# A four-layer graph network: edges sorted by destination alone, permuted by TensorE, and source means added from pairs of tiles

## Chip, cores and metric

The kernel runs on one core of a Trainium2 chip. The metric is the device time of one execution in microseconds (us). Before the change it is 3293.04 us, the median of 3 runs (3286.85 to 3298.67).

## The reference, cut to what matters

There are N = 10000 nodes with D = 512 features, and E = 5000 edges, each with a source `src`, a destination `dst` and an attribute row of 512 features. Four layers follow one another. Each takes `h = relu(layernorm(x))` and adds its result to `x`. All is float32.

```
agg = segment_sum(h[src], dst)                        # layer 0, GIN
u   = relu(batch_norm((h + agg) @ W1 + b1)); x += h + relu(batch_norm(u @ W2 + b2))
norm = dis[src] * dis[dst];  dis = 1/sqrt(deg)        # layer 1, two GCN convolutions with self loops
out  = segment_sum((h @ W)[src] * norm, dst) + b
out[dst] += products of 16 segments of h[src] and edge_attr along 64 paths     # layer 2
h_out = segment_mean(h[src] - edge_attr, dst)         # layer 3, messages in both directions
h_in  = segment_mean(h[dst] - edge_attr, src)
z = concat(h @ WS.T + WS_b, h_out @ WO.T + WO_b + h_in @ WI.T + WI_b) @ mlp_w.T + mlp_b
x += where(z >= 0, z, prelu_a * z)
```

Sums over edges are needed by destination in all layers and by source in the last one only.

## The kernel before

The edges are padded to 5120 and lie in ET = 40 tiles of 128, ten groups of GT = 4 tiles. The program is a row of stages, each a block of five instruction streams (SP issues plain loads and stores, POOL the indirect transfers that gather or scatter 128 rows by an index column, and TensorE (PE), VectorE (DVE), ScalarE (ACT) compute). A block ends when all its streams have ended. The streams wait for one another on semaphores, in an order that is written out by hand; nothing is scheduled by a planner.

**Sorting.** `sort_edges` sorts the edges twice by counting, by destination (q = 0) and by source (q = 1). A key is split into its high part (80 values) and its low part (128). DVE makes one-hot tables `hot_hi` and `hot_lo` of both parts (L349, L352) and, from the key row that is broadcast to all partitions (`krow_i`), a table `hit` of edges by high part (L358, L359). PE counts the edges of each key and tile with them (L312, L313), and ACT copies the counts out. DVE turns them into running counts by a scan (L390), counts ties in an edge's own tile (L395), and makes the tables of degrees, means and segment ends (L397 to L414). Then PE picks for each edge its row of running counts (L449), and DVE picks the column (L421): that less the ties is the edge's place.

**Placing and folding.** `place_edges_and_fold` scatters 40 packed records (place, key, other end, edge number) of the destination order to `smeta` in DRAM through POOL (`scatter_edges`, L475). Beside it PE folds the weights of the last layer into three matrices: it turns `mlp_w` (32 transposes, L528), makes 12 products of 48 matmuls (L537) and one constant row of 8 matmuls (L541). Such an f32 matmul is two instructions in the trace.

**Indexing.** `index_edges(q)` loads the sorted records back from DRAM and makes, for each tile, a matrix `same` with a one where two edges of the tile have one key: DVE spreads the keys on a diagonal (L647), PE broadcasts them (L690), DVE compares (L651). It makes the list `node` of rows to which a tile's sums go (where a key's run goes on in the same tile, a row aside), and the lists for the runs that a tile's border cuts. q = 0 is indexed ahead of the first layer (`ginseg`, L950 is its first gather), q = 1 between `batch_norm_coefficients` "bn2" and `gin_out`. The 40 scatters of q = 1 stand at the start of POOL's stream in `gin_down`, followed by 80 fetches of degrees; the means' factors of q = 1 are fetched by 40 transfers in `gin_out`.

**Messages.** `sum_messages` handles twenty groups, ten by destination and then ten by source. For a group POOL gathers x rows of the other end (L1945) and, in the source half, the attribute rows too (L1950); in the destination half SP loads them from `attr_sorted`. DVE and ACT normalise and subtract into `z`. PE multiplies `z` by `same`, which sums the rows of equal key and turns them (L2083), and multiplies by the folded weights (L154 to L156). DVE or ACT copies the result to `out` (ACT L2047 in the source half), and POOL scatters it to `sides` four groups later: plain writes in the destination half, additions in the source half (L1962). SP keeps the last row of each tile, and at the end two further additions bring the sums of the cut runs (`add_cut_sum`, L875). `last_layer` follows.

Of the kernel before, what the change touches and what calls it, by code (L numbers as in the profile page):

```python
# [162 lines left out]
def make_tables(nc, ctx):  # L163
# [12 lines left out]
    t.last = [sb(f"last{q}", [P, NB], I32) for q in range(2)]  # L176
    t.dis = sb("dis", [P, NB], F32)
    t.pack = sb("pack", [P, 2, ET, 5], I32)
    t.other = [sb(f"other{q}", [P, ET], I32) for q in range(2)]
    t.eid = [sb(f"eid{q}", [P, ET], I32) for q in range(2)]  # L180
    t.key = [sb(f"key{q}", [P, ET], I32) for q in range(2)]
    t.etab = [sb(f"etab{q}", [P, ET, TAB], I32) for q in range(2)]
    t.share = [sb(f"share{q}", [P, ET], F32) for q in range(2)]
    t.node = [sb(f"node{q}", [P, ET], I32) for q in range(2)]
    t.cut_node = [sb(f"cut_node{q}", [ET, 1], I32) for q in range(2)]
    t.dis_other = sb("dis_other", [P, ET], F32)
    t.cut_rows = [sb(f"cut_rows{q}", [ET, 1], I32) for q in range(2)]
    t.cut_dest = [sb(f"cut_dest{q}", [ET, 1], I32) for q in range(2)]
    t.cut_same = [sb(f"cut_same{q}", [ET, ET], F32) for q in range(2)]
# [4 lines left out]
    t.smeta = [dram(f"smeta{q}", [EP + 1, 4], I32) for q in range(2)]  # L194

# [15 lines left out]
def sort_edges(nc, t, src, dst):  # L211

    keys = (dst, src)
    with ExitStack() as ctx:
        ctx.enter_context(nc.cleanup_on_exit())
        def sb(name, shape, dt=F32):
            return ctx.enter_context(nc.sbuf_tensor(name, shape, dt))

        ktile = sb("ktile", [ET, 2, P], I32)
        ktile_f = sb("ktile_f", [ET, 2, P])  # L220
        kcol = sb("kcol", [P, 2, ET])
        kcol_i = sb("kcol_i", [P, 2, ET], I32)
        hi_i = sb("hi_i", [P, 2, ET], I32)
        lo_i = sb("lo_i", [P, 2, ET], I32)
        hi_f = sb("hi_f", [P, 2, ET])
        lo_f = sb("lo_f", [P, 2, ET])
        eid_f = sb("eid_f", [P, ET])
        krow_i = sb("krow_i", [P, 2, EP], I32)
        hrow_i = sb("hrow_i", [NB, 2, EP], I32)
        hit = hrow_i[:].bitcast(F32)  # L230
        later = sb("later", [P, P])
        before = sb("before", [NB, NB])
        hot_hi = sb("hot_hi", [P, 2, ET, NB], BF16)
        hot_lo = sb("hot_lo", [P, 2, ET, P], BF16)
        unit = sb("unit", [P, 2], BF16)
        count = sb("count", [NB, 2, P, ET])
        rowsum, offset = sb("rowsum", [NB, 2]), sb("offset", [NB, 2])
        total = sb("total", [NB, 2, P])
        endf = sb("endf", [NB, 2, P])
        lastf = sb("lastf", [NB, 2, P])  # L240
        some = sb("some", [NB, 2, P])
        disf = sb("disf", [NB, P])
        tabs = sb("tabs", [NB, P, TAB], I32)
        zeros = sb("zeros", [P, D])
        tie_scratch, scratch = sb("tie_scratch", [P, 8, P]), sb("scratch", [P, 8, P])
        upto = sb("upto", [P, 2, ET])
        tie = sb("tie", [P, 2, ET])
        rank = sb("rank", [P, 2, ET])
        pack = t.pack
        psum = [ctx.enter_context(nc.psum_tensor(f"sort_ps{i}", [P, 512], F32)) for i in range(8)]  # L250

        def sem(name):
            return nc.alloc_semaphore(name)


        padded, loaded, rows_loaded, made = sem("padded"), sem("loaded"), sem("rows_loaded"), sem("made")
        step, turned, zstored = sem("sort_step"), sem("turned"), sem("zstored")
        evacuated, counted, row_counted, fenced = sem("evacuated"), sem("counted"), sem("row_counted"), sem("fenced")
        with nc.Block() as block:
            @block.sync  # L260
            def _(sp):
                sp.wait_ge(padded, 1)
                full = E // P
                for q in range(2):
                    sp.dma_start(ktile[0:full, q, :], keys[q][0:full * P].rearrange("(t p) -> t p", p=P)).then_inc(loaded, 16)
                    sp.dma_start(ktile[full:ET, q, 0:E - full * P], keys[q][full * P:E].rearrange("(t p) -> t p", t=1)).then_inc(loaded, 16)
                sp.wait_ge(padded, 2)
                for q in range(2):
                    sp.dma_start(krow_i[:, q, 0:E], keys[q].rearrange("(o e) -> o e", o=1).to_broadcast([P, E])).then_inc(rows_loaded, 16)
                sp.wait_ge(made, 1)  # L270
                for q, table in enumerate((t.seg_in,)):
                    sp.dma_start(table[ZROW:TROWS, :], zeros[0:TROWS - ZROW, :]).then_inc(zstored, 16)
                sp.wait_ge(zstored, 16)

            @block.gpsimd
            def _(pl):
                nc.gpsimd.memset(ktile[:], PADKEY).then_inc(padded, 1)
                nc.gpsimd.memset(krow_i[:, :, E:EP], PADKEY).then_inc(padded, 1)
                nc.gpsimd.memset(zeros[:], 0.0).then_inc(made, 1)
                nc.gpsimd.memset(t.ident[:], 1.0)  # L280
                nc.gpsimd.memset(t.ones[:], 1.0)
                nc.gpsimd.memset(later[:], 1.0)
                nc.gpsimd.memset(before[:], 1.0)
                nc.gpsimd.memset(unit[:, 0:1], 0.0)
                nc.gpsimd.memset(unit[:, 1:2], 1.0)
                nc.gpsimd.memset(t.eps[:], LN_EPS)
                nc.gpsimd.iota(t.rowiota[:], pattern=[[1, P]], base=0, channel_multiplier=0, allow_small_or_imprecise_dtypes=True)
# [4 lines left out]

                nc.gpsimd.affine_select(out=later[:], in_=later[:], compare_op=ALU.is_gt, fill=0.0, base=0, pattern=[[1, P]], channel_multiplier=-1)
                nc.gpsimd.affine_select(out=before[:], in_=before[:], compare_op=ALU.is_gt, fill=0.0, base=0, pattern=[[1, NB]], channel_multiplier=-1).then_inc(made, 1)

            @block.tensor
            def _(pe):
                pe.wait_ge(made, 3)
                pe.wait_ge(step, 1)
                for q in range(2):  # L300
                    mm = nc.tensor.transpose(psum[q][:, 0:ET], ktile_f[:, q, :], t.ident[0:ET, 0:ET])
                mm.then_inc(turned, 1)
                pe.sem_inc(evacuated, 4)
                for q in range(2):
                    pe.wait_ge(step, 10 + 2 * q)
                    nc.tensor.matmul(psum[6][0:NB, q:q + 1], hot_hi[:, q, 0, :], unit[:, 0:1], start=True, stop=False)
                    with pe.Fori(0, ET // 8) as i:
                        for b in range(2):
                            pe.wait_ge(evacuated, 10 * q + 2 * i + b + 3)
                            for j in range(4):  # L310
                                tile = DS(8 * i + 4 * b + j, 1)
                                nc.tensor.matmul(psum[6][0:NB, q:q + 1], hot_hi[:, q, tile, :].rearrange("p o n -> p (o n)"), unit[:, 1:2], start=False, stop=False)  # L312
                                mm = nc.tensor.matmul(psum[2 + 2 * q + b][0:NB, j * P:(j + 1) * P], hot_hi[:, q, tile, :].rearrange("p o n -> p (o n)"),  # L313
                                                      hot_lo[:, q, tile, :].rearrange("p o n -> p (o n)"), start=True, stop=True)
                            mm.then_inc(counted, 1)
                    nc.tensor.matmul(psum[6][0:NB, q:q + 1], hot_hi[:, q, 0, :], unit[:, 0:1], start=False, stop=True).then_inc(row_counted, 1)

            @block.scalar
            def _(a):
                for q in range(2):  # L320
                    with a.Fori(0, ET // 8) as i:
                        for b in range(2):
                            a.wait_ge(counted, 10 * q + 2 * i + b + 1)
                            a.sem_inc(fenced, 1)
                            nc.scalar.copy(count[:, q, :, DS(8 * i + 4 * b, 4)], psum[2 + 2 * q + b][0:NB, :].rearrange("p (t n) -> p n t", n=P)).then_inc(evacuated, 1)

            @block.vector
            def _(v):
# [6 lines left out]

                v.wait_ge(padded, 1)
                v.wait_ge(loaded, 64)
                link(nc.vector.tensor_copy(ktile_f[:], ktile[:]))
                v.wait_ge(turned, 1)
                for q in range(2):  # L340
                    link(nc.vector.tensor_copy(kcol[:, q, :], psum[q][:, 0:ET]))
                link(nc.vector.tensor_copy(kcol_i[:], kcol[:]))
# [5 lines left out]
                for q in range(2):  # L348
                    link(nc.vector.tensor_tensor(  # L349
                        hot_hi[:, q], t.rowiota[:, 0:NB].rearrange("p (o n) -> p o n", o=1).to_broadcast([P, ET, NB]),  # L350
                        hi_f[:, q, :].rearrange("p (t o) -> p t o", o=1).to_broadcast([P, ET, NB]), ALU.is_equal))
                    link(nc.vector.tensor_tensor(  # L352
                        hot_lo[:, q], t.rowiota[:, :].rearrange("p (o n) -> p o n", o=1).to_broadcast([P, ET, P]),
                        lo_f[:, q, :].rearrange("p (t o) -> p t o", o=1).to_broadcast([P, ET, P]), ALU.is_equal))
                v.wait_ge(padded, 2)
                v.wait_ge(rows_loaded, 32)
                for q in range(2):
# [335 lines left out]

def tile_done(g, k):

# [1680 lines left out]
```

## Time and profile before

| what | us |
|---|---|
| median of 3 runs | 3293.04 (3286.85 to 3298.67) |
| the profiled execution | 3283.56 |
| its span in the trace | 3281.7 |
| sorting, to the next block | 0 to 154 |
| placing and folding | 154 to 221 |
| indexing of q = 0, to the first gather of ginseg | 221 to 249.65 |
| indexing of q = 1, to gin_out | 1331 to 1359 |
| messages | 2659 to 3006 |
| last layer | 3006 to 3282 |

Busy in the whole span: PE 2563.3 us (78%), DVE 1984.2 (60%), ACT 1217.0 (37%), POOL 1057.5 (32%). Times in the trace are counted from the span's start. A row of the timeline gives the start, the duration, the engine, the line, the operation with output and inputs, and in brackets how long the engine was idle before it and what released it. A duration can overlap that of the next instruction on its engine, so that the distance of two starts is the price of one.

### The profile page before, as it was taken

What the parts mean: (1) busy time and instruction counts of PE and PEld (TensorE: products, weight loads), DVE (VectorE), ACT (ScalarE), POOL (GpSimd) and SP (SyncE); (2) the same over time, 40 slices, a digit from 0 to 9 for tenths busy, and PEclk for the clock granted to TensorE, in tenths of its full rate; (3) what the DMA queues carried; (4) which work ended last, traced back from release to release, by engine and by line L of the source; (5) the groups of instructions that cost most, each with busy time, mean ns of one, the idle gap of its engine ahead of it and who ended that gap; (6) DMA issues with size and microseconds to landing.
All of it is one profiled execution on the core that took longest, in us unless ns stands there. A gap on an engine that the chain in (4) does not pass through costs nothing. (4 is left out here: it accounts for less than half of the span.)

```text
span 3281.7 us, 38585 instructions
## 1 busy us (share of the span) xinstructions
PE 2563.3 (78%) x11435; PEld 2008.9 (61%) x11435; DVE 1984.2 (60%) x4567; ACT 1217.0 (37%) x2012; POOL 1057.5 (32%) x1059
## 2 busy tenths in 40 slices
PE   4485599999499999333559975999488839996999
PEld 3432488888488888233147762878355528884887
DVE  7624456655454444588558860777476547663897
ACT  2016244444243343266535542111122113453554
POOL 0044211110465000310422224322563325773444
PEclk9997799999799999655779997999698869997999
DMA  1127554553676664487767748899655346787674
GB/s 64 42 68 235 182 188 167 190 168 132 221 236 232 242 236 161 152 312 277 237 236 233 232 137 287 308 311 306 226 145 132 53 157 211 214 176 164 231 252 166
DMA packets 279784, 649.74 MB, mean 198 GB/s; under 512 B 52536, under 2 KB 55687, under 8 KB 266434
## 3 DMA queue, kind: packets, MB, share of 16 engines
q1 hardware_dynamic: 172576, 346.27, 30.1%
q0 software_dynamic: 66272, 178.92, 20.9%
q10 hardware_dynamic: 40800, 122.89, 9.7%
q8 instruction: 67, 1.10, 0.1%
q14 instruction: 69, 0.57, 0.1%
HBM read 383.81 MB, written 264.18 MB: 197 GB/s over the span
## 5 line engine op out<-in xcount | busy, mean ns | idle before, releaser
L154 PE MATMUL down_ps<-down_zh,down_wl 128*128 128x512 f32 (+1 forms) x640 | 250.5, 391 | 42.5 <-DVE down_zl L1364 42.5
L154 PE MATMUL gcn_rps<-gcn_wh,gcn_al 128*128 128x512 f32 x632 | 250.6, 396 | 10.3 <-DVE gcn_al L1594 10.2
L154 PE MATMUL up_yps<-up_ah,up_wl 128*128 128x512 f32 (+1 forms) x640 | 251.1, 392 | 1.4 <-DVE up_al L1105 1.4
L156 PE MATMUL down_ps<-down_zh,down_wh 128*128 128x512 f32 (+1 forms) x640 | 250.3, 391 | 0.0
L155 PE MATMUL down_ps<-down_zl,down_wh 128*128 128x512 f32 (+1 forms) x640 | 250.3, 391 | 0.0
L156 PE MATMUL up_yps<-up_ah,up_wh 128*128 128x512 f32 (+1 forms) x640 | 248.4, 388 | 0.0
L156 PE MATMUL gcn_rps<-gcn_wh,gcn_ah 128*128 128x512 f32 x632 | 246.5, 390 | 0.0
L155 PE MATMUL gcn_rps<-gcn_wl,gcn_ah 128*128 128x512 f32 x632 | 246.3, 390 | 0.0
L155 PE MATMUL up_yps<-up_al,up_wh 128*128 128x512 f32 (+1 forms) x640 | 246.2, 385 | 0.0
L1357 DVE CAST down_zh<-down_z 128x512 fp32r<-128x512 f32 (+1 forms) x160 | 71.6, 447 | 243.7 <-PE down_ps L156 222.0
L1878 PE MATMUL path_total<-path_term,ident 128*128 128x256 f32 x640 | 151.4, 398 | 59.9 <-DVE path_term L1818 59.5
L1110 DVE BATCH_NORM_STATS2 stats<-up_y 128x512 f32 (+2 forms) x160 | 105.3, 677 | 152.0 <-ACT up_y L1154 152.0
L1642 ACT CAST gcn_ah<-gcn_tps 128x512 fp32r<-128x512 f32 x158 | 84.0, 596 | 282.2 <-PE gcn_tps L1675 281.8
L1878 PEld LDWEIGHTS path_total<-path_term,ident 128*128 128x128 f32 x640 | 124.5, 199 | 87.6 <-issue 69.8
L1470 PE MATMUL out_ps<-ident,out_u 128*128 128x128 f32 x316 | 71.7, 420 | 132.6 <-ACT out_u L1441 132.6
L1563 POOL DMA_INDIRECT gcn_agg<-seg_a,gcn_index x158 | 151.4, 958 | 67.8 <-issue 36.0
L154 PEld LDWEIGHTS down_ps<-down_zh,down_wl 128*128 128x128 f32 x640 | 120.7, 189 | 70.7 <-issue 42.6
L1154 ACT ACTIVATE up_y<-up_yps,up_bias 128x512 f32<-128x512 f32 (+1 forms) x160 | 104.0, 673 | 158.6 <-PE up_yps L156 149.5
L2187 POOL TENSOR_TENSOR last_out<-last_x,last_side 128x512 f32<-128x512 f32 x79 | 102.2, 1294 | 176.5 <-DVE last_side L2240 176.5
L1334 ACT ACTIVATE down_y<-down_ps,down_bias 128x512 f32<-128x512 f32 (+1 forms) x80 | 53.3, 679 | 261.1 <-PE down_ps L156 260.6
L1470 PEld LDWEIGHTS out_ps<-ident,out_u 128*128 128x128 f32 x316 | 64.4, 226 | 139.7 <-issue 80.8
L1818 DVE SCALAR_TENSOR_TENSOR path_term<-path_h,path_coef,path_attr 128x256 f32 x320 | 131.5, 480 | 28.6 <-PE path_total L1878 19.7
(368 smaller groups left out, 6691.3 us busy)
## 6 DMA issues: line engine op xcount, KB each, us to landing
y<-up_y ACTq DMA_DIRECT2D x38, 1024.0 KB, 3.9
down_z<-y SPq DMA_DIRECT2D x19, 2048.0 KB
sides<-down_const SPq DMA_DIRECT2D x20, 1024.0 KB
seg_a<-gcnseg_out SPq DMA_DIRECT2D x20, 1024.0 KB, 6.1
up_x<-in_x SPq DMA_DIRECT2D x19, 1024.0 KB, 5.6
y<-down_y ACTq DMA_DIRECT2D x19, 1024.0 KB, 4.5
out_x<-in_x SPq DMA_DIRECT2D x19, 1024.0 KB, 8.1
out_u<-y SPq DMA_DIRECT2D x19, 1024.0 KB, 10.4
```

What stands on the lines that cost most here:

```text
L154: nc.tensor.matmul(out, wl, ah, start=first, stop=False)
L155: nc.tensor.matmul(out, wh, al, start=False, stop=False)
L156: return nc.tensor.matmul(out, wh, ah, start=False, stop=last)
L1110: nc.vector.bn_stats(stats[:, m, DS(g, 1), :].rearrange("p o s -> p (o s)"), y[:, m, 0:(TAIL if tail else GR)]).then_inc(measured, 1)
L1154: nc.scalar.activation(y[:, m, 0:cols], y_ps[m % 4][:, 0:cols], ACT.Identity, bias=bias[:, 0, m:m + 1]).then_inc(biased, 1)
L1357: nc.vector.tensor_copy(zh[:, m, 0:cols], z[:, par, m, 0:cols]).then_inc(halved, 1)
L1470: mm = nc.tensor.transpose(psum[4 * par + k][:, c, :], u[:, slot, c, k * P:(k + 1) * P], t.ident[:])
L1563: nc.gpsimd.indirect_dma_start(out=agg[:, par, k, :], out_offset=None, in_=t.seg_in, in_offset=bass.IndirectOffsetOnAxis(ap=index[:, par, ...
L1642: nc.scalar.copy(ah[:, par, k], turn_ps[k][:]).then_inc(halved, 1)
L1818: nc.vector.scalar_tensor_tensor(term[:, done % TERMS, :].rearrange("p (t k) -> p t k", k=EXT), h[:, first_col:first_col + BT, DS(one, EXT ...
L1878: nc.tensor.matmul(total[:, DS(at[n % 4], BT * EXT)], t.ident[:], term[:, done % TERMS, :], start=False, stop=False).then_inc(accumulated, 1)
L2187: nc.gpsimd.tensor_tensor(out[:, par, k, :], x[:, slot, k, :], side[:, slot, k, :], ALU.add).then_inc(finished, 1)
```

## The change

The sorting, placing, folding and the indexing of q = 0 become one block, and the edges are sorted by destination alone. The three payload values (key, other end, edge number) no longer go through DRAM: one-hot tables of the place's low part (`at_lo`) and of its high part, multiplied by a value (`values`), go into 40 accumulating matmuls that leave the sorted columns in PSUM. PE's stream is: turn the keys, turn `mlp_w`, count, fold, pick, arrange, spread. In the source half of the messages the edges stay in destination order. `index_sources` (in the place of `index_edges(1)`) makes `same[1]` for equal sources in a tile and `same_next` for equal sources in the two tiles of a pair; an edge whose source stands again later in the pair sends its row aside. It also counts the sources for the means' factors, into `share_tab`. The x rows of that half are those of the edge's own key, and its attributes are loaded by SP from `attr_sorted`. A tile's sum may now share a node with any other pair's, so that each pair of additions waits until all additions before it have landed.

```diff
-        sort_edges(nc, t, src, dst)
-        place_edges_and_fold(nc, t, wo_w, wi_w, ws_w, mlp_w, wo_b, wi_b, ws_b, mlp_b)
-        index_edges(nc, t, 0)
+        sort_edges(nc, t, src, dst, wo_w, wi_w, ws_w, mlp_w, wo_b, wi_b, ws_b, mlp_b)
...
-            index_edges(nc, t, 1)
+            index_sources(nc, t, src)
             gin_out(nc, t, x, coef2)
```

In `sort_edges`, PE's stream from the counting on, and DVE's around the arranging:

```diff
+                pe.wait_ge(hot, 2)
+                for tile in range(ET):
...
+                    nc.tensor.matmul(psum[4][0:NB, 0:1], hot_hi[:, tile, :], unit[:], start=tile == 0, stop=tile == ET - 1)
+                    mm = nc.tensor.matmul(psum[1 + four % 2][0:NB, j * P:(j + 1) * P], hot_hi[:, tile, :], hot_lo[:, tile, :], start=True, stop=True)
...
+                pe.wait_ge(mlp_copied, 2 * DC)
+                for i in range(3 * DC):
+                    n, c = i // DC, i % DC
+                    if c == 0:
+                        pe.wait_ge(w_loaded[n], 16)
+                    if i >= 3:
+                        pe.wait_ge(taken, i - 2)
+                    for j in range(DC):
+                        mm = nc.tensor.matmul(bank(i)[:], weights[:, n % 2, j, c * P:(c + 1) * P], mlp_t[:, (DC if n else 0) + j, :], start=j == 0, stop=j == DC - 1)
+                    mm.then_inc(produced, 1)
...
+                pe.wait_ge(scanned, 1)
+                for four in range(ET // 4):
...
+                        mm = nc.tensor.matmul(psum[four % 4][:, j * P:(j + 1) * P], hit[:, tile * P:(tile + 1) * P], count[:, :, tile], start=True, stop=True)
+                    mm.then_inc(picked, 1)
+
+                pe.wait_ge(taken, 3 * DC)
+                for tile in range(ET):
+                    if tile % 10 == 0:
+                        pe.wait_ge(placed, tile // 10 + 1)
+                    mm = nc.tensor.matmul(psum[6][:, 0:3 * ET], at_lo[:, tile, :], values[:, :, tile, :], start=tile == 0, stop=tile == ET - 1)
+                mm.then_inc(arranged, 1)
...
+                link(nc.vector.tensor_tensor(at_hi[:], t.rowiota[:, 0:ET].rearrange("p (o n) -> p o n", o=1).to_broadcast([P, ET, ET]),
+                                             place_hi_f[:].rearrange("p (t o) -> p t o", o=1).to_broadcast([P, ET, ET]), ALU.is_equal))
+                for c in range(3):
+                    ins = nc.vector.tensor_tensor(values[:, c], at_hi[:], payload[:, c].rearrange("p (t o) -> p t o", o=1).to_broadcast([P, ET, ET]), ALU.mult)
+                link(ins)
+                for ten in range(ET // 10):
...
+                    nc.vector.tensor_tensor(at_lo[:, tiles], t.rowiota[:, :].rearrange("p (o n) -> p o n", o=1).to_broadcast([P, 10, P]),
+                                            place_lo_f[:, tiles].rearrange("p (t o) -> p t o", o=1).to_broadcast([P, 10, P]), ALU.is_equal).then_inc(placed, 1)
...
+                v.wait_ge(arranged, 1)
+                nc.vector.tensor_copy(keyx[:, 0:ET], psum[6][:, 0:ET]).then_inc(keyed, 1)
+                nc.vector.tensor_copy(t.other[0][:], psum[6][:, ET:2 * ET])
+                nc.vector.tensor_copy(t.eid[0][:], psum[6][:, 2 * ET:3 * ET])
```

`index_sources`, the turn of four tiles on DVE and what follows; PE sums `masked` and `back` over their rows (6 small matmuls a turn) to know the edges that go aside:

```diff
+                        nc.vector.tensor_tensor(diag[:, four % 2], t.ident[:].rearrange("p (o n) -> p o n", o=1).to_broadcast([P, 4, P]), keys_of(4 * four, 4), ALU.mult).then_inc(diagd, 1)
...
+                        link(nc.vector.tensor_tensor(t.same[1][:, 4 * one:4 * one + 4, :], rows, keys_of(4 * one, 4), ALU.is_equal))
+                        nc.vector.tensor_tensor(t.same_next[:, 2 * one:2 * one + 2, :], rows[:, 1::2], keys_of(4 * one, 2, 2), ALU.is_equal)
+                        nc.vector.tensor_tensor(back[:, par], rows[:, 0::2], keys_of(4 * one + 1, 2, 2), ALU.is_equal)
+                        nc.vector.tensor_tensor(masked[:, par], t.same[1][:, 4 * one:4 * one + 4, :], over[:].rearrange("p (o n) -> p o n", o=1).to_broadcast([P, 4, P]), ALU.mult).then_inc(same_made, 1)
...
+                pe.wait_ge(hot, 2)
+                for tile in range(ET):
+                    mm = nc.tensor.matmul(psum[3][0:NB, 0:P], hot_hi[:, tile, :], hot_lo[:, tile, :], start=tile == 0, stop=tile == ET - 1)
+                mm.then_inc(counted, 1)
```

`sum_messages`:

```diff
+                def add_pair(g, k):
...
+                    wait_copied(pl, g, k + 1)
+                    if first + k:
+                        pl.wait_ge(added, 16 * (first + k))
+                    for tile in (first + k, first + k + 1):
+                        nc.gpsimd.indirect_dma_start(out=table, out_offset=bass.IndirectOffsetOnAxis(ap=t.node[1][:, tile:tile + 1], axis=0),
+                                                     in_=out[:, g % 2, tile - first, :], in_offset=None, compute_op=ALU.add).then_inc(added, 16)
...
                     for k in range(GT):
...
+                        if g < ALL:
+                            gather(g, k)
+                        if BEHIND <= g < EG + BEHIND:
+                            place(g - BEHIND, k)
+                        elif g >= EG + BEHIND and k % 2:
+                            add_pair(g - BEHIND, k - 1)
+                pl.wait_ge(added, 16 * ET)
+                add_cut_sum(nc, pl, t, cut, table)
...
+                        if g >= EG + 2:
+                            a.wait_ge(added, 64 * (g - 1 - EG))
...
+                            if paired:
+                                mm = nc.tensor.matmul(turn_ps[k][:, c, :], z[:, par, k - 1, c * P:(c + 1) * P], across[:, par, k // 2, :], start=False, stop=True)
```

`BEHIND` is 4. In `gin_down` POOL starts with the 80 fetches (`fetch_degrees`), without the 40 scatters; in `gin_out` 40 fetches of one number each (`fetch_source_shares`) take the place of 40 of a record of eight.

## Rows read from the trace of the kernel before

**Rows 1.** Groups by line, 0 to 153 us: count, busy us, mean ns, idle before.

```profile
L395 DVE SCALAR_TENSOR_TENSOR tie_scratch<-krow_i,kcol,later 128x128 f32<-128x128 f32 x80 | 28.1, 351 | 5.4 <-DVE tie_scratch L395 3.4 <-DVE count L390 0.5 <-issue 0.4
...
L390 DVE TENSOR_TENSOR_SCAN count<-ones,offset,count 80x5120 f32<-80x5120 f32 x2 | 21.8, 10880 | 0.1
...
L313 PEld LDWEIGHTS sort_ps<-hot_lo,hot_hi 128*80 x80 | 11.3, 141 | 0.1
...
L352 DVE TENSOR_TENSOR hot_lo<-rowiota,lo_f 128x5120 bf16<-128x5120 f32 x2 | 11.0, 5492 | 0.1
```

**Rows 2.** Timeline of the sorting, DVE and PE.

```profile
104.95 0.40 DVE L397 COPY endf<-count 80x256 f32<-80x256 f32 x1
...
114.96 0.29 DVE L421 SCALAR_TENSOR_TENSOR scratch<-sort_ps,hot_lo 128x128 f32<-128x128 f32 x1 [0.47 <-DVE tabs L414]
...
117.58 6.71 PE L449 MATMUL sort_ps<-count,hrow_i 80*128 80x128 f32 x26
```

**Rows 3.** Groups by line, 154 to 222 us.

```profile
L537 PE MATMUL fold_ps<-fold_mlp_t,fold_w 128*128 128x512 f32 x96 | 41.5, 593 | 0.7 <-ACT fold_mlp_t L548 0.7
...
L541 PE MATMUL fold_ps<-fold_mlp_t,fold_wide 128*128 128x512 f32 x16 | 7.0, 592 | 0.0
L528 PE MATMUL fold_ps<-ident,fold_mlp 128*128 128x128 f32 x32 | 6.4, 392 | 13.8 <-DMA fold_mlp<-in_L_gnn_mlp_w 13.8
```

**Rows 4.** Timeline of the indexing of q = 0, DVE and POOL.

```profile
226.36 1.29 DVE L647 TENSOR_TENSOR diag<-ident,keyf 128x512 f32<-128x512 f32 x2
...
242.05 0.18 DVE L652 COPY other<-meta 128x40 int32<-128x40 int32 x1
...
249.65 0.96 POOL L950 DMA_INDIRECT ginseg_x<-in_x,other  x1 [19.23 <-DVEq L751]
```

**Rows 5.** Timeline at both ends of the indexing of q = 1.

```profile
1331.21 0.37 SPq L614 DMA_DIRECT2D meta<-smeta  x1
...
1358.79 0.40 SPq L67 DMA_DIRECT2D out_x<-in_x  x1
```

**Rows 6.** Timeline of the source half: POOL's additions, PE's sums of two groups.

```profile
2857.66 1.63 POOL L1962 DMA_INDIRECT sides<-msg_out,node  x1 [0.30 <-issue]
...
2890.50 3.73 PE L2083 MATMUL msg_tps<-msg_same,msg_z 128*128 128x128 f32 x32
...
2904.97 1.27 PE L2083 MATMUL msg_tps<-msg_same,msg_z 128*128 128x128 f32 x10
```

**Rows 7.** Windows: busy us of PE, PEld, DVE, ACT, POOL; granted clock, DMA share, GB/s.

```profile
48.00:72.00 24.00, 1.36 (x6) 1.28 (x7) 22.53 (x7) 1.28 (x1) 0.00 (x0) 1.00 0.00 0
...
163.00:222.00 59.00, 54.62 (x144) 27.25 (x144) 1.67 (x4) 11.60 (x20) 32.94 (x38) 1.00 0.29 99
222.00:250.00 28.00, 13.85 (x22) 4.14 (x22) 17.31 (x46) 0.62 (x1) 1.33 (x2) 0.70 0.21 6
...
2880.00:2910.00 30.00, 30.00 (x166) 26.03 (x166) 18.12 (x45) 17.27 (x30) 23.90 (x21) 1.00 0.85 178
```

**Rows 8.** Timeline of the end of the messages, POOL and SP.

```profile
2988.21 1.55 POOL L1962 DMA_INDIRECT sides<-msg_out,node  x1 [1.16 <-ACT msg_out L2047]
2993.71 1.44 POOL L875 DMA_INDIRECT sides<-msg_cut_ends,cut_node  x1 [3.94 <-DMA sides<-msg_out,node]
2997.47 1.43 POOL L875 DMA_INDIRECT sides<-msg_cut_ends,cut_node  x1 [2.33 <-DMA sides<-msg_cut_ends,cut_node]
...
3006.27 0.37 SPq L2154 DMA_DIRECT2D last_rest<-in_L_gnn_prelu_a  x1
```

**Rows 9.** Transfers: issues, KB each, median us from issue to landing.

```profile
krow_i<-in_dst SPq DMA_DIRECT2D x1, 2500.0 KB, 8.7
...
tab<-tabs SPq DMA_DIRECT2D x1, 320.0 KB, 2.6
...
x<-path_h,node POOLq DMA_INDIRECT x40, 6.9
...
sides<-msg_out,node POOLq DMA_INDIRECT x27, 5.3
```

More of the change, by code:

```diff
@@ L223, in sort_edges @@
[L223 to L242, printed above, removed]
+        kcol_i, hi_i, lo_i = (sb(n, [P, ET], I32) for n in ("kcol_i", "hi_i", "lo_i"))
+        hi_f, lo_f, eid_f = (sb(n, [P, ET]) for n in ("hi_f", "lo_f", "eid_f"))
@@ L298, in _ @@
                 pe.wait_ge(made, 3)
-                pe.wait_ge(step, 1)
+                pe.wait_ge(cast, 1)
                 for q in range(2):
-                    mm = nc.tensor.transpose(psum[q][:, 0:ET], ktile_f[:, q, :], t.ident[0:ET, 0:ET])
+                    mm = nc.tensor.transpose(psum[0][:, q * ET:(q + 1) * ET], ktile_f[:, q, :], t.ident[0:ET, 0:ET])
                 mm.then_inc(turned, 1)
[L303 to L316, printed above, removed]
@@ new lines, in _ @@
+                for four in range(ET // 4):
+                    pe.wait_ge(diagd, four + 1)
+                    if four >= 2:
+                        pe.wait_ge(same_made, four - 1)
+                    nc.tensor.matmul(psum[four % 2][:], t.ones[:], diag[:, four % 2].rearrange("p a b -> p (a b)"), start=True, stop=True).then_inc(spread, 1)
+                pe.wait_ge(ended, 2)
+                nc.tensor.matmul(psum[7][0:ET, 0:ET], t.ones[0:ET, 0:ET], diag_end[:], start=True, stop=True).then_inc(end_spread, 1)
@@ L327, in _ @@
+                a.wait_ge(squared, 1)
+                nc.scalar.activation(disf[:], total[:], ACT.Sqrt, bias=t.ones[0:NB, 0:1]).then_inc(squared, 1)
             @block.vector
@@ new lines, in _ @@
+                pe.wait_ge(made, 2)
+                for four in range(ET // 4):
+                    pe.wait_ge(diagd, four + 1)
+                    if four >= 2:
+                        pe.wait_ge(same_made, four - 1)
+                    nc.tensor.matmul(psum[four % 2][:], t.ones[:], diag[:, four % 2].rearrange("p a b -> p (a b)"), start=True, stop=True).then_inc(spread, 1)
+                    if four:
+                        drop(four - 1, pe)
+                drop(ET // 4 - 1, pe)
+                pe.wait_ge(cast, 1)
@@ new lines, in _, with fetch_degrees @@
+                link(nc.vector.tensor_scalar(share[:], psum[3][0:NB, 0:P], 1.0, None, ALU.max))
+                nc.vector.reciprocal(share[:], share[:]).then_inc(shared, 1)
+def fetch_degrees(nc, pl, t, fetched, listed):
+    for index in (t.other[0], t.key[0]):
+        for tile in range(ET):
+            nc.gpsimd.indirect_dma_start(out=t.etab[:, tile, :], out_offset=None, in_=t.tab,
+                                         in_offset=bass.IndirectOffsetOnAxis(ap=index[:, tile:tile + 1], axis=0)).then_inc(fetched, 16)
+        if index is t.other[0]:
+            pl.wait_ge(fetched, 16 * ET)
+            nc.gpsimd.tensor_copy(t.dis_other[:], t.etab[:, :, 2].bitcast(F32)).then_inc(listed, 1)
+            pl.wait_ge(listed, 1)
+    pl.wait_ge(fetched, 32 * ET)
+    nc.gpsimd.tensor_copy(t.share[0][:], t.etab[:, :, 4].bitcast(F32)).then_inc(listed, 1)
```

714 lines of the change are left out of this document (346 added, 368 removed).

## The prediction

> **What bounds the kernel now.** I read the windows view first, to know the stages; then the groups by line of those that the diff rewrites; then timeline, transfers and waits at their borders. The kernel is a row of stages with a fence between each pair, so a stage's length goes into the total one for one. Three places change.
>
> The head, up to the first gather of ginseg. No engine bounds it throughout. To 154 it is VectorE's chain for both keys: one-hot tables, scans, ties, then picks that TensorE feeds [rows 1, 2]. From 154 to 221 it is TensorE's fold, transposes of 6.4 us, 96 product instructions in 41.5 and 16 in 7.0 [rows 3], with POOL's 40 scatters beside them. From 221 to the first gather at 249.65 VectorE indexes again [rows 4].
>
> The second index: meta load at 1331.21, gin_out's first at 1358.79 [rows 5]: 27.6 us in which nothing else runs.
>
> The message stage. TensorE is busy for all of 30.00 us while POOL is busy for 23.90 and the DMA engines for 0.85 of the time [rows 7]: TensorE bounds it, but POOL and DMA follow close. Its end is a string of landings: last add 2988.21, two cut sums 2993.71 and 2997.47, next stage 3006.27 [rows 8].
>
> **Part 1, the head in one block.** The TensorE rows of the head ran at granted clock 1.00 [rows 7]. The new path, in us from the start:
> - One pair of one-hot tables, 8320 columns at L352's 5.49 for 5120 [rows 1], is 9; hrow and hit, 5120 columns each, cost no more than L352 apiece. VectorE is through with these by 28, and TensorE is later, so nothing here gates.
> - TensorE must first turn mlp_w. 2.5 MB of krow land 8.7 after their issue [rows 9], which comes within the first 3 us; 2 MB behind it at that rate, 7, land near 19. Transposes 6.4 [rows 3]: 26. Counting 40 tiles, two instructions each whose weight loads take 141 ns [rows 1], is 11: 37.
> - VectorE: 40 ties at 0.35 = 14.0 and one scan 10.9 [rows 1], from 37: 62. But TensorE's queue has the fold before the picks: 41.5 + 7.0 [rows 3] from 37.5, so picks start at 86. That costs the chain 24 us of VectorE idle, yet removes the whole fold stage.
> - 40 picks are 80 instructions at 0.26 (26 of them took 6.71 us [rows 2]) = 20.8: 107. Last pick, rank and five small of 0.2 each 2; at_hi and three values, 1600 columns each at L352's rate, 4 x 1.75 = 7; four at_lo, one L352 in all, 5.5 [rows 1]: 121.5, the first of them at 117.5. Tables for one key are half of the 9.6 that stand between 104.95 and the first pick at 114.96 [rows 2], with the smaller waits: 127.
> - The arranging, 80 instructions of 128x128 by 120 f32 columns, has no row. From below: 0.117 each (32 such with 128 columns in 3.73 us [rows 6]), which leaves it hidden behind at_lo and the tables: 127. From above: a pick's 0.26, 20.8 from 117.5: 138. A pick's operand strides over 160 bytes, the values lie in runs of 40 neighbours, which is nearer the lower row; I take 0.15, 12 us: 129.5.
> - Then index work without its loads: keyx and ends 2, diag and same 15.7 (226.36 to 242.05), and the 7.6 from there to the first gather, block change included [rows 4], plus table copies and bconst 1.2: first gather at 156. Bounds 148 (arranging hidden, 5 us less for loads that come earlier than taken) to 168 (138, and 3 us of slips).
>
> Gain 249.65 - 156 = 93 (82 to 102). The 40 scatters ran beside the fold and give little by themselves; what counts is that the fold now lies beside VectorE's ties and scan, and that one key is sorted.
>
> **Part 2, index_sources** takes the place of 27.6 us. It needs no loads at its start. Ten turns: diag and same 1.4 of the 1.57 that a turn took [rows 4], two of half that size 0.35 each, masked of the size of same 0.65: 2.7 each, 27. Then cast, transpose, five small: 2.5. hot_hi and hot_lo 9. Histogram, 40 at 0.14 = 5.6, or twice that at the lower clock, which the mean of 0.70 in the like work of 222 to 250 [rows 7] makes possible. Five small, max and reciprocal 2.3; store 2.6 (as the larger tab's [rows 9]); change 1. Sum with 2 for start: 52, against 27.6: loss 25 (21 to 30).
> gin_down loses 40 scatters and gin_out fetches 4 bytes for 32: both POOL streams end inside TensorE-bound stages of 200 us and more, so 0.
>
> **Part 3, source side of messages.** TensorE gains 16 instructions per group at 0.117: 1.9 on a period of 14.5 (the sums of two groups begin at 2890.50 and 2904.97 [rows 6]), in ten groups 19. POOL loses four of its twelve transfers a group, and the attributes come as one plain load. POOL gains a wait: a pair of adds starts only when all before have landed. Behind that wait in POOL's queue stand the gathers of the group four ahead; behind the landing stands ACT, whose copies reuse out two groups later. A pair's cycle C: first issue 1.9 (1.63 and 0.30 between two [rows 6]), then issue to landing of the second. Its price: median 5.3 in this stretch; 5.50 for the lone last add, 2988.21 to 2993.71; 6.9 in the path stage [rows 8, 9]. I take 5.5, the row of the same transfer with nothing queued: C = 7.4, two pairs 14.8 in a period of 16.4. Bounds 7.2 to 8.8. So TensorE still bounds. At the end the last pair waits for the one before (about +4), and one cut sum (3.76) goes: they cancel. Loss 19 (16 to 36).
> The row shows 5.5 us for an add of 256 KB. The Trainium skill, "DMA: Bandwidth & Descriptors", section "Anatomy of one DMA", gives about 2.0 us fixed, most of it the receipt of the write, plus bytes over 436 GB/s: 2.6 for an add, an estimate, and C = 4.5. It speaks against chaining landings, yet by its figure the chain would stay far from TensorE's period, and the sum would be lower only by the 3 us of one landing at the end; the trace's 5.5 disagrees and decides.
>
> **Sum.** -93 + 25 + 19 = -49. The profiled execution took 3283.56 (span 3281.7 and 1.9 around it), 9.5 below the median of the runs, below the fastest of them. So 3235 in a profile, and 3293 - 49 = **3244** as a median.
>
> **Rivals.**
> 1. The chain of adds becomes the bound. The first pair can start at 2857.66 [rows 6], twenty follow: the next stage starts at 2857.7 + 20C + 8.8, a loss of 20C - 140; above C = 7.9 that exceeds TensorE's 19. For it: DMA engines 0.85 busy, landings of 6.9 in the path stage. Against: 5.3 measured here under the same load. At C = 8.8 the loss is 36: 3261; to C = 9.5, 50: 3275.
> 2. The other side: the same chain, with C above 10.4, eats 93 - 25 = 68; above 10.9 the kernel is slower by 0.3%. At 11.5 it gives 3315. No row shows a landing of 9; but no row shows adds that wait for each other with gathers between them.
> 3. The head shrinks more: arranging hidden, no slips, index_sources 21: -102 + 21 + 16 = -65: 3228.
> 4. The fold runs at the lower level. TensorE idles up to 18 us before it, and in 222 to 250 the granted clock fell to 0.70 behind sparse work. Fold, picks and counting, 80 us, would take 80 more: -49 + 80 = +31: 3324; half of it, 3284. Against: 1.00 through 48 to 72 with TensorE busy 1.36 of 24 us, and in the fold after 13.8 idle ones [rows 3, 7].
> The Trainium skill, "TensorE: Matmul & The Clock Gate", section "HAM oscillation", says that idle gaps put the clock back to 1.2 GHz; by that the fold of before would have started slow, and the trace does not agree.
> 5. The change doesn't do what it says: something else holds the first gather (a weight load, const_row's store). The store follows bconst, 2 us before the index's end, and takes 2: at most 5 us. Loads before 30 are far from the fold's end.
>
> **How the numbers follow.** Chances: forecast 0.56, with its own range 3232 to 3257; rival 1 0.17; rival 2 0.06; rival 3 0.14; rival 4 0.04; rival 5 0.03. A measurement of this kernel can tell some 0.3%, 10 us, from no change. Faster takes the forecast and rivals 1, 3 and 5, 0.90, less 0.02 for the far edge of rival 1: 0.88. Same: that edge, 0.02 of rival 2 (C of 10.0 to 10.9) and 0.02 of rival 4: 0.06. Slower: the other 0.04 and 0.02: 0.06. The range leaves out rivals 2 and 4 and the far edges of 1 and 3: 3215 to 3276; the lower edge takes 13 us off rival 3, since executions differ by 12.
>
> **What would show it.** First ginseg gather at 148 to 168; picks' start right behind the last fold product near 86, VectorE idle before them; arranging near 0.2 or less per instruction; granted clock 1.00 to 130. bn2's end to gin_out's first load 52. In the message stage a period near 16.4 with TensorE full, and pairs of adds 7.4 apart when POOL is behind; next stage 19 later after its start. Wrong it would be if pairs are over 8 apart, if the fold or the picks run at half clock, or if the arranging costs more than a pick.

## The result, and the profile after

The changed kernel takes 3238.87 us, the median of 4 runs (3235.76 to 3253.10); the kernel before took 3291.47 beside it. The ratio is 0.9852, with a 95% interval of 0.9821 to 0.9883: 1.5% faster, 52.6 us by the medians, where 49 were forecast. A second measurement of the same code on another chip (below) gave 0.9841 (0.9824 to 0.9859).

The profiled execution has a span of 3237.8 us, 43.9 less than before. The stages, each from its first load or gather to that of the next, in both traces:

| stage | before | after | forecast |
|---|---|---|---|
| head, to the first gather of ginseg | 249.7 | 146.1 (-103.6) | -93 |
| indexing ahead of gin_out | 27.6 | 45.5 (+17.9) | +25 |
| messages | 348.0 | 379.4 (+31.4) | +19 |
| second GCN convolution | 294.2 | 306.5 (+12.3) | 0 |
| all others together | 2362.2 | 2360.3 (-1.9) | 0 |

The three stages that the change touches give -54.3. The code of the second GCN convolution is the same. In the nine further profiled executions below, which leave it alone too, it took 298.5 to 306.4 (304.4 in the middle), a spread of 8 us by chance. All nine lie above the 294.2 of the one trace of before, by 4 to 12 us. One trace can't tell whether it was a short one or whether the change lengthens this stage, so that this row stays open. Three terms were each off by 7 to 12 us, in both directions, and the sum came out 4 off the medians.

The head after the change, TensorE and POOL in the timeline (it answers to [rows 2 to 4]):

```profile
17.06 5.73 PE L347 MATMUL sort_ps<-ident,sort_mlp 128*128 128x128 f32 x32 [12.55 <-DMA sort_mlp<-in_L_gnn_mlp_w]
...
28.93 0.31 PE L356 MATMUL sort_ps<-sort_hot_lo,sort_hot_hi 128*80 128x128 bf16 x1
...
29.86 43.91 PE L372 MATMUL sort_ps<-sort_mlp_t,sort_w 128*128 128x512 f32 x96
73.61 7.03 PE L377 MATMUL sort_ps<-sort_mlp_t,sort_wide 128*128 128x512 f32 x16
80.48 20.27 PE L386 MATMUL sort_ps<-sort_count,sort_hrow_i 80*128 80x128 f32 x80
111.91 11.48 PE L393 MATMUL sort_ps<-sort_hrow_i,sort_krow_i 128*128 128x120 f32 x80 [11.16 <-DVE sort_krow_i L500]
...
146.07 0.98 POOL L977 DMA_INDIRECT ginseg_x<-in_x,other  x1 [17.82 <-POOLq L214]
```

One reads the stream as forecast: transposes as soon as mlp_w has landed, counting, the fold without a gap, the picks right behind it at 80.48, then a wait for VectorE, then the arranging. What came earlier is the beginning: mlp_w at 17, and the counting of 40 tiles from 22.6 to 29.2, 0.16 for each.

The message stage in the timeline: TensorE's sums of two groups, three pairs of adds in the middle, then the end (it answers to [rows 6, 8]):

```profile
2785.06 1.27 PE L2114 MATMUL msg_tps<-msg_same,msg_z 128*128 128x128 f32 x10
...
2801.31 1.27 PE L2114 MATMUL msg_tps<-msg_same,msg_z 128*128 128x128 f32 x10
...
2885.53 1.55 POOL L1989 DMA_INDIRECT sides<-msg_out,node  x1 [4.17 <-DMA sides<-msg_out,node]
2887.39 1.56 POOL L1989 DMA_INDIRECT sides<-msg_out,node  x1 [0.30 <-issue]
2893.58 1.55 POOL L1989 DMA_INDIRECT sides<-msg_out,node  x1 [4.63 <-DMA sides<-msg_out,node]
2895.44 1.56 POOL L1989 DMA_INDIRECT sides<-msg_out,node  x1 [0.30 <-issue]
2901.60 1.55 POOL L1989 DMA_INDIRECT sides<-msg_out,node  x1 [4.60 <-DMA sides<-msg_out,node]
...
2920.82 0.69 ACT L2078 ACTIVATE msg_out<-msg_rps,share 128x512 f32<-128x512 f32 x1 [2.03 <-PE msg_rps L156]
...
2941.11 1.55 POOL L1989 DMA_INDIRECT sides<-msg_out,node  x1 [4.72 <-DMA sides<-msg_out,node]
2942.97 1.56 POOL L1989 DMA_INDIRECT sides<-msg_out,node  x1 [0.31 <-issue]
2948.47 1.46 POOL L902 DMA_INDIRECT sides<-msg_cut_ends,cut_node  x1 [3.93 <-DMA sides<-msg_out,node]
...
2959.15 0.35 SPq L2186 DMA_DIRECT2D last_rest<-in_L_gnn_prelu_a  x1
```

TensorE's period is 16.25, as forecast. But each pair of adds takes 8.0 us (2885.53, 2893.58, 2901.60), and the last row of ACT ends at 2921.5 while the last pair starts at 2941.11: 19.6 us late. The windows of that end (columns as in [rows 7]):

```profile
2890.00:2920.00 30.00, 30.00 (x158) 25.78 (x157) 7.84 (x12) 9.72 (x17) 11.89 (x8) 1.00 0.51 62
2920.00:2948.00 28.00, 1.74 (x6) 0.37 (x4) 0.00 (x0) 1.27 (x2) 10.25 (x7) 0.61 0.58 74
```

TensorE is full to 2920 and then has 28 us with nothing to do, while POOL issues pairs and waits. From 2800 to 2940 the view of waits has POOL waiting 46.9 us in 15 waits for adds to land.

Earlier in the stage some pairs stand further apart than 8.0. One of them, POOL and SP in the timeline:

```profile
2799.48 1.86 POOL L1989 DMA_INDIRECT sides<-msg_out,node  x1 [2.09 <-DMA sides<-msg_out,node]
2799.87 0.36 SPq L2142 DMA_DIRECT2D msg_attr<-attr_sorted  x1
2801.64 1.58 POOL L1989 DMA_INDIRECT sides<-msg_out,node  x1 [0.30 <-issue]
...
2810.00 1.63 POOL L1989 DMA_INDIRECT sides<-msg_out,node  x1 [4.18 <-ACT msg_out L2078]
```

Four of the twenty pairs take 9.3 to 10.6 us until the next (from 2780.71, 2799.48, 2817.91 and 2834.99), the others 7.4 to 8.4. Beside each of the four runs a load of 1 MB of attributes, issued by SP at 2783.62, 2799.87, 2816.12 and 2832.39, and by the view of transfers their second adds land 6.6 to 7.8 us after their issue (the row at 2810.00 names ACT, but the add of 2801.64 lands at 2809.2). The gathers of x stand between the short pairs of that time as well. A fifth load, at 2848.63, has no such pair. Two further traces of this chain below (the changed kernel again, and no sums across a pair) have four and five such long pairs, all begun before the last load had landed. No run leaves the loads out, so that this is read from what coincides.

### The profile page after: what moved, and what is told of

It is laid out like the page before. It is cut to its first block and busy times, and to the rows that moved or that the text cites. A ratio compares the mean times of both kernels' runs of the same rounds, so it can differ in the third digit from the quotient of the medians.

```text
span 3237.8 us, 37921 instructions
## 1 busy us (share of the span) xinstructions
PE 2556.9 (79%) x11615; PEld 2006.3 (62%) x11615; DVE 1953.3 (60%) x4430; ACT 1211.3 (37%) x2007; POOL 941.4 (29%) x941
## 3 DMA queue, kind: packets, MB, share of 16 engines
q1 hardware_dynamic: 157044, 353.76, 31.4%
```

## The experiments

The theories: **chain**, the pairs of adds, each waiting for all before it, bound the message stage at its end; **TensorE**, that of the prediction, in which only the added matmuls and one link at the end count. The first four kernels ran on one chip, beside 7 runs of the kernel before (median 3277.58). Message stages are counted from the first load of `const_row` to the first load of the last layer.

**The changed kernel again.** No edit.

> The changed kernel once more, as the yardstick of the others. Median 3239, within 8. The message stage (first load of the constant row to the first load of the last layer) 379 us, twenty pairs of adds 8.4 us apart. The second GCN convolution took 294.2 us in the trace of before and 306.5 in that of after, with the same code: if that is chance from one execution to the next, it is between these here; if the change did it, it is 306 again.

Median 3226.60 (3226.30 to 3233.79), ratio 0.9841. Messages 377.9, twenty pairs 8.3 us apart in the mean. The second GCN convolution took 298.8, where the first execution had 306.5: 7.7 us between two executions of one code, and neither as short as the 294.2 of before.

**Adds without waits.**

```diff
-                    if first + k:
-                        pl.wait_ge(added, 16 * (first + k))
...
-ap=t.node[1][:, tile:tile + 1]
+ap=t.node[0][:, tile:tile + 1]
```

`added` also became one semaphore for each half of `out`.

> The adds of the source half go to the rows listed for the destinations, which are all different, so that no add has to wait for another; the sums by source are left out that way, the transfers keep their number and size. Theory chain (the pairs of adds, 8.4 us each, bound the stage): TensorE's end at 2920 sets it, the last add lands about 2927 and the next stage begins near 2938 instead of 2959: 21 us less, 3218. Theory TensorE (the one of the prediction, the chain hidden but for its last link): 4 us less, 3235.

Median 3208.84 (3207.18 to 3213.73), 17.8 less than the changed kernel beside it; messages 360.9, 17.1 less than beside it and 18.5 less than in the first trace. The end of the stage in its timeline:

```profile
2909.39 0.69 ACT L2077 ACTIVATE msg_out<-msg_rps,share 128x512 f32<-128x512 f32 x1 [2.03 <-PE msg_rps L156]
...
2912.21 1.56 POOL L1987 DMA_INDIRECT sides<-msg_out,node  x1 [0.31 <-DMA sides<-msg_out,node]
2918.17 1.46 POOL L902 DMA_INDIRECT sides<-msg_cut_ends,cut_node  x1 [4.41 <-issue]
...
2928.56 0.35 SPq L2185 DMA_DIRECT2D last_rest<-in_L_gnn_prelu_a  x1
```

The last add starts 2 us behind the last copy. That copy ends 342 us behind the stage's start with the chain and without it, so that the chain holds up nothing of TensorE's, and all that it costs lies behind. The edit also sends the adds to other rows, but at the end they land after 5.2 us in the median, much as with the chain (4.9), so that the rows are not what helped. The chain theory's 21 was nearly met; TensorE's 4 was not.

**No sums across a pair.**

```diff
-                            if paired:
-                                mm = nc.tensor.matmul(turn_ps[k][:, c, :], z[:, par, k - 1, c * P:(c + 1) * P], across[:, par, k // 2, :], start=False, stop=True)
```

> The 16 matmul instructions per group that sum across a pair are left out (so are those sums), the chain of adds stays. Theory chain: only the chain's start moves, by about 2 us: 0 to 3 us less, 3237. Theory TensorE: 10 groups of 1.8 us less, 3221.

Median 3232.21 (3227.04 to 3238.30), ratio 0.9854; messages 381.0. A tenth less work of TensorE in this half, and nothing gained: TensorE is not what bounds the stage.

**Both edits.**

> Both at once: adds to different rows without waits, and no sums across a pair. Theory chain: 21 us for the chain and then, with TensorE the bound, 18 for the matmuls: 3200, message stage near 340. Theory TensorE: 4 and 18: 3217.

Median 3193.78 (3191.22 to 3194.17): 32.8 less than the changed kernel, messages 343.5. Without the chain the same matmuls are worth 17.4 us of the stage (360.9 less 343.5), with it nothing. Against the 348.0 of before, 343.5 also tells what the rest of the change gives there: 4.5 us, about the one cut sum less.

The next four ran on another chip (before 3286.36, median of 7).

**Half rows.** What a link costs: the adds see the table as rows of 256.

```diff
-nc.gpsimd.indirect_dma_start(out=table, ...
+nc.gpsimd.indirect_dma_start(out=table.rearrange("r (h d) -> (r h) d", h=2), ...
-in_=out[:, g % 2, tile - first, :]
+in_=out[:, g % 2, tile - first, 0:D // 2]
```

> Each add of the source half moves 128 rows of 256 numbers instead of 512, to other rows of the table (the second half of each sum is left out); number, order and waits of the adds stay. It prices the parts of a pair's cycle, 8.4 us: theory transfer (an add keeps the DMA engines for 1.8 us per 256 KB, so that the second of a pair lands behind the first): 1.8 less, 6.6 a pair and the message stage at TensorE's 361. Theory latency (issue 1.9 and a fixed time to the landing): at most 0.6 less, 7.8 a pair or more, message stage 368 or more.

One run, 3213.04; messages 361.8, the figure of the kernel without a chain. One pair near its end:

```profile
2890.96 1.55 POOL L1989 DMA_INDIRECT sides<-msg_out,node  x1 [3.05 <-DMA sides<-msg_out,node]
2892.82 1.56 POOL L1989 DMA_INDIRECT sides<-msg_out,node  x1 [0.30 <-issue]
2897.35 1.55 POOL L1989 DMA_INDIRECT sides<-msg_out,node  x1 [2.97 <-DMA sides<-msg_out,node]
```

A pair takes 6.4, 1.6 less than with whole rows; all of it is between the second add's issue and the next pair, 4.53 instead of 6.2. The issue is the same 1.86. The view of transfers, asked for one add at a time, has the time from issue to landing: for the last add of the kernel before (2988.21), for a second add of the changed kernel (2895.44), and for one with half rows (2892.82):

```profile
sides<-msg_out,node POOLq DMA_INDIRECT x1, 4.7
sides<-msg_out,node POOLq DMA_INDIRECT x1, 5.4
sides<-msg_out,node POOLq DMA_INDIRECT x1, 3.8
```

So a link is 1.9 to the second issue, then 5.4 to its landing (3.8 with half rows), then 0.75 until POOL's next transfer begins. The saving is what the transfer theory forecast (6.6 a pair, stage 361), but its reason is right in part only. With half rows the first add of the pair (2890.96) lands after 3.8 as well, so that the second does not queue. With whole rows the first (2893.58) takes 4.8 and the second 5.4: of the 1.6 us, 1.0 is an add's own bytes, and some 0.5 that the second lands behind the first.

**Picks ahead of the fold's end.** TensorE's queue in the head, shortened:

```diff
+                products(range(0, 6))
                 pe.wait_ge(scanned, 1)
...
+                products(range(6, 9))
+                pe.wait_ge(taken, 9)
...
+                products(range(9, 3 * DC))
```

> TensorE's queue in the head holds six products of the fold, then the picks, three products, the arranging, the spreads, and the last three products and the constant; all work stays. If the fold in front of the picks is what holds the head (VectorE idle 28 us between its scan and the first pick), the picks start near 53 instead of 80.5, and with TensorE then busy nearly throughout the first gather comes near 133 instead of 146: 13 us less, ratio to the kernel before 0.980. If the loads or VectorE's chain hold it, 146 stays, ratio 0.984.

Median 3220.21 (3217.46 to 3225.28), ratio 0.9814 (0.9791 to 0.9837); first gather at 131.6.

```profile
28.68 20.85 PE L377 MATMUL sort_ps<-sort_mlp_t,sort_w 128*128 128x512 f32 x48
50.43 20.35 PE L387 MATMUL sort_ps<-sort_count,sort_hrow_i 80*128 80x128 f32 x80 [0.90 <-DVE sort_count L493]
70.60 12.45 PE L377 MATMUL sort_ps<-sort_mlp_t,sort_w 128*128 128x512 f32 x24
83.72 9.19 PE L395 MATMUL sort_ps<-sort_hrow_i,sort_krow_i 128*128 128x120 f32 x80 [0.68 <-ACT sort_mlp L439]
...
110.17 10.57 PE L377 MATMUL sort_ps<-sort_mlp_t,sort_w 128*128 128x512 f32 x24
120.57 7.03 PE L420 MATMUL sort_ps<-sort_mlp_t,sort_wide 128*128 128x512 f32 x16
```

The picks start as soon as the scan lets them, 30 us earlier, and 14.5 of it reach the first gather; now TensorE's own sum of work holds the head: between 28.0 and 128.0 it is idle for some 5 us. By the time of the whole kernel the gain is 9 to 12 us (0.9814 against the 0.9841 and 0.9852 of the changed kernel), and the intervals overlap.

**Halves woven together.** Groups of both halves alternate, and all add:

```diff
-            return g // EG, (g % EG) * GT
+            return g % 2, g // 2 * GT
...
+                        if g >= BEHIND and g % 2 == 0 and k == GT - 1:
+                            add(g - BEHIND, 0, GT)
+                        if g >= BEHIND and g % 2 == 1 and k % 2:
+                            add(g - BEHIND, k - 1, 2)
```

> The groups of the messages alternate between destination and source half, and the destination half adds too (without the constant, which the table holds already), each group of four as one link of the chain. Thirty links, 20 of 8.4 and 10 of 12 us (three issues of 1.9 and a landing of 6.2), 288 us, now have TensorE's whole 310 to run beside. Theory chain: the drain of 28 us behind TensorE's end shrinks to some two links and the message stage takes 352 instead of 379, ratio to the kernel before 0.976. Theory TensorE alone: nothing changes. If the longer chain stalls POOL's gathers, the stage gets longer than 379.

Median 3224.44 (3220.17 to 3228.97), ratio 0.9824 (0.9799 to 0.9848). From the first attribute load to the last layer 364.4, where the changed kernel has 379.0: 14.6 gained instead of 27. Its end:

```profile
2914.02 0.69 ACT L2062 ACTIVATE msg_out<-msg_rps,share 128x512 f32<-128x512 f32 x1 [2.03 <-PE msg_rps L156]
...
2928.49 1.56 POOL L1982 DMA_INDIRECT sides<-msg_out,node  x1 [4.56 <-DMA sides<-msg_out,node]
2930.35 1.56 POOL L1982 DMA_INDIRECT sides<-msg_out,node  x1 [0.30 <-issue]
2936.16 1.45 POOL L902 DMA_INDIRECT sides<-msg_cut_ends,cut_node  x1 [4.25 <-DMA sides<-msg_out,node]
```

The drain, from the end of the last copy to the cut sum, is 21.5 us instead of 27.0. The thirty links took 307 us (2628.87 to 2936.16), not 288, and TensorE is busy for 286 of them. The direction of the chain theory was right, the price of a link again too low. By itself the ratio is not clear of the changed kernel's.

**Both edits in one kernel.**

> Both edits together: if they are independent, 13 and 27 us off the changed kernel, ratio to the kernel before 0.972, some 3200 us where the changed kernel takes 3239.

Median 3210.31 (3206.93 to 3213.36), ratio 0.9782 (0.9760 to 0.9804): faster than both kernels, by 2.2% and by some 0.7% (against 0.9852 and 0.9841, and clear of the interval of the latter). The two gains add up to about 29 us on paper; by the ratios some 20 are seen.

**The fold last.** As with the picks ahead, but all twelve products and the constant behind the spreads.

```diff
-                products(range(0, 6))
...
-                products(range(6, 9))
...
-                products(range(9, 3 * DC))
+                products(range(0, 3 * DC))
```

> The whole fold stands at the end of TensorE's queue in the head, behind the picks, the arranging and the spreads, so that it lies beside nothing of VectorE's. It splits the head's gain of 103 us into its two reasons. Theory order (what counts is that the fold lies beside VectorE's ties and scan, as the prediction says): the fold's 51 us come back nearly whole, the first gather near 190 or later. Theory one key (most of the gain is one sort instead of two, and no scatters, records in DRAM and blocks between): picks near 51 and spreads done near 110 as with the picks moved ahead, then 44 and 7 of fold, its store and the block's end: first gather near 166, 20 later than in the changed kernel and still 84 earlier than before.

One run, 3254.05 (before beside it 3292.33). TensorE and POOL in its timeline:

```profile
51.48 20.43 PE L386 MATMUL sort_ps<-sort_count,sort_hrow_i 80*128 80x128 f32 x80 [21.58 <-DVE sort_count L489]
...
110.70 41.47 PE L377 MATMUL sort_ps<-sort_mlp_t,sort_w 128*128 128x512 f32 x96
...
163.02 0.98 POOL L987 DMA_INDIRECT ginseg_x<-in_x,other  x1 [63.63 <-POOLq L214]
```

With the fold beside nearly nothing of VectorE's (5.0 busy us from 110 to 162) the first gather still comes 87 us earlier than before. One sort instead of two, without scatters, records and blocks between, is most of the head's gain; these are not told apart. The overlap is 17 of the 103.6 in the changed kernel's order, and 31 with the picks ahead.

## Why the prediction was right, and what in it was not

**The sum** held (49 forecast, 52.6 measured, inside the range), but by luck: errors of 11, 7 and 12 us cancel. -93 was -103.6, +25 was +17.9, +19 was +31.4. Two of the prediction's own signs of being wrong came as well: pairs are over 8 apart, and the picks ran at a granted 0.64 (the mean from 80 to 101), where 1.00 was expected to 130.

**Head.** Path and order were right, down to the picks behind the fold at 80.5 (86 forecast) and VectorE idle before them. Three sizes were off. Counting a tile takes 0.16, not 0.28: the two weight loads of 141 ns from [rows 1] were added up, which is the pace of the kernel before (starts 15.91 and 16.17), where they stand in a loop. Written out, two tiles start 0.09 apart (22.62 and 22.72), and ACT's copies, 0.62 for four tiles, make the 0.16. That it is the loop was not tried alone. With mlp_w two us earlier that makes 7 us at the fold's start, of which the fold, at 0.95 of the clock, gave back 2. The tail from the arranging to the first gather took 22.6 instead of 26.5. The arranging itself was 0.14 per instruction (11.48 for 80), near the 0.15 chosen. But with the picks ahead it was 0.115 (9.19), which is the prediction's lower row of 0.117; the difference goes with the clock:

```profile
112.00:123.40 11.40, 11.39 (x80) 11.20 (x80) 10.47 (x21) 0.40 (x1) 0.00 (x0) 0.79 0.01 1
```

```profile
83.70:93.00 9.30, 9.19 (x80) 9.01 (x80) 8.40 (x19) 1.67 (x2) 0.00 (x0) 1.00 0.00 0
```

The first is the changed kernel, the second the one with the picks ahead. In the changed kernel the arranging ended with VectorE's table work at 123.4, as the lower bound had it, so that this cost nothing. One sentence was wrong in weight: "what counts is that the fold now lies beside VectorE's ties and scan". The fold put last shows that to be 17 us of 103.6.

**index_sources.** 45.5 instead of 52. From one turn to the next it is 2.3 us instead of 2.7, as the rows of DVE show:

```profile
1227.09 0.42 DVE L678 TENSOR_TENSOR source_masked<-same,source_over 128x512 bf16<-128x512 bf16 x1
1227.42 0.69 DVE L668 TENSOR_TENSOR source_diag<-ident,source_keyf 128x512 f32<-128x512 f32 x1
1228.02 0.68 DVE L675 TENSOR_TENSOR same<-source_ps,source_keyf 128x512 bf16<-128x512 f32 x1
```

`masked` was priced like `same`, 0.65, but has bf16 on every side: the next instruction starts 0.33 behind it, against 0.60 behind `diag`. The Trainium skill, "VectorE: DVE Perf Modes", section "The perf-mode tier table", has this operation twice as fast on bf16 alone, and these starts agree. But the first turn waits for TensorE, and the ten together took 25.5 (1222.77 to 1248.27), only 1.5 less than the 27 forecast. The other 5 us are five terms too high by some 1 us each: the start, the cast and transpose, the histogram (4.6 for 5.6), the small operations, which ran beside it, and the store with the change of blocks (2.4 for 3.6).

**Messages.** The step that failed is "I take 5.5, the row of the same transfer with nothing queued: C = 7.4", and with it "At the end the last pair waits for the one before (about +4)". The two figures that looked like one price, the median of 5.3 and the 5.50 of the last add, are not the same distance. The 5.3 of [rows 9] is from issue to landing; the 5.50 is from issue to the start of the next transfer, and the last add had landed after 4.7. The usual landing of 5.3 and the 0.8 behind it would have given 6.1, and C = 8.0, which is what the pairs take where no load runs beside them. Two such cycles are 16.1 against TensorE's 16.25, so that a delay is never made good, and the four long pairs add some 8 us: over the stage the mean C is 8.4 (2780.71 to 2948.47 for 20 pairs). The two pairs of a group are copied 3 to 4 us apart (ACT ends 2918.1 and 2921.5 in the last group) and wait for each other and for the groups before. At the end that is 19.6 us, not 4. Rival 1, with a chance of 0.17, is what happened: its formula, 20C - 140, gives 28 with this C, the first pair began 1.5 later in its stage than there, and the end took 1.9 longer, together the 31.4 measured. That TensorE's matmuls cost 19 was right as a price (17.4 once the chain is away), but in this kernel they are hidden beside the chain.

**Clock.** Rival 4 did not come: the fold ran at 0.95 and took 43.9 instead of 41.5. How near it was, the next section but one tells.

## What to carry to other kernels

A chain of transfers that wait for each other's landing is priced from issue to the next issue, the time behind the landing included, in a row with the loads beside it that will run there; and where its pace comes within some per cent of the engine that it runs beside, its lag is paid in full at the end. When work of two engines is merged into one block, look where the long independent part stands in the in-order queue: six of twelve products ahead of the picks, and the others in later gaps, gave a head 14.5 us shorter than all twelve ahead. A sum of several terms can be right while none of its terms is, so the stages should be compared one by one.

## What the runs showed of the hardware that was not expected

The picks do not depend on TensorE's clock. Windows of the kernel before, of the changed kernel, and of the one with the fold last:

```profile
117.00:154.00 37.00, 32.09 (x130) 31.80 (x128) 22.28 (x153) 0.00 (x0) 0.00 (x0) 1.00 0.00 0
```

```profile
30.00:80.00 50.00, 50.00 (x111) 21.98 (x112) 21.39 (x80) 8.31 (x13) 0.00 (x0) 0.95 0.23 84
80.00:101.00 21.00, 20.75 (x82) 19.23 (x80) 8.69 (x73) 0.00 (x0) 0.00 (x0) 0.64 0.00 0
```

```profile
30.00:50.00 20.00, 0.00 (x0) 0.00 (x0) 19.96 (x78) 0.00 (x0) 0.00 (x0) 0.50 0.00 0
50.00:71.00 21.00, 19.52 (x78) 19.55 (x79) 9.80 (x73) 0.00 (x0) 0.00 (x0) 0.50 0.00 0
110.00:162.00 52.00, 49.03 (x116) 21.35 (x114) 5.01 (x22) 7.02 (x12) 0.00 (x0) 1.00 0.22 81
```

The 80 instructions took 20.27 us at a granted 0.64 and 20.43 at 0.50, 0.253 and 0.255 each, and before 0.258 each at 1.00 [rows 2]. So something other than the array's clock limits them. Their weight loads are busy for nearly as long as they are (19.2 and 20.8 of 21 us), and their operand strides over 160 bytes; neither was tried. And the clock did fall: to 1.2 GHz, the 0.50 of the windows, through 20 us in which TensorE was idle and through the picks behind them, though TensorE was busy then; in the changed kernel it fell within the picks, right behind a full fold. The Trainium skill, "TensorE: Matmul & The Clock Gate", section "HAM oscillation", which the prediction set aside by [rows 7], does agree with the idle 20 us here, where the kernel before had kept 1.00 through 24 us nearly idle. What made the difference stays open. It cost the fold behind it nothing, which ran at 1.00 again.

Executions of one and the same stage differ more than was allowed for: the second GCN convolution took 298.5 to 306.5 in the ten traces with the change, 8 us apart, as much as the smallest of the three errors above.
